# A decoder layer on one core: the attention heads of four batches as one chain of slots

## The chip, the cores and the metric

The kernel runs on one core of one Trainium2 chip. The metric is the device time of one execution in microseconds (us). The engines have names: PE is the matmul engine (PEld its weight loads), DVE the vector engine, ACT the scalar engine, POOL the GpSimd engine, SP the engine that issues all DMA transfers here.

## The reference

One pre-norm decoder layer in f32 on x of 4 batches x 512 rows x 512 columns, with a context of 4 x 512 x 256:

```python
x = x + attention(layernorm(x))          # 16 query heads of 128, one key head and one value head
x = x + cross(layernorm(x), context)     # softmax((ctx Wq + bq)(ctx Wk + bk)^T); out[l, m] = sum_n ln(x)[l, n] * prob[m, n]
x = x + ffn(layernorm(x))                # gate and up 512 -> 4096, gelu(gate) * up, down; weights are 4-bit codes with block scales
```

## The kernel before, in words

The program has two parts. The first (here: the attention) does the first two lines for each batch and begins the third; the second (the FFN) walks over 16 groups of 256 columns of the hidden layer. The change lies in the first part only; the code from `with ExitStack() as ffn` on is the same in both kernels.

**Precision.** A product is made of three matmuls (`mm3`): every operand is split into a high and a low half, `hi` by ACT and `lo` by DVE (for weights by POOL), and hi x hi, hi x lo and lo x hi are summed in one of eight PSUM banks. So each product is followed by an eviction on ACT and one on DVE before its bank is free. `ps_q` holds the queries and most other small products, `ps_pv` the product of probabilities and values, `ps_s[0]` and `ps_s[1]` the scores, `acc[0..3]` the projected output summed over heads.

**The pipeline of heads.** A batch has 16 heads and, as a 17th (`XH`), the softmax of the cross product. Each head has four tiles of 128 rows (j = 0 to 3), and each goes: scores (PE) -> `neg_max` (DVE) -> exponential (ACT) -> 1/sum (DVE) -> `prob` high half (ACT, here called the split) -> low half (DVE) -> DMA transpose of both halves to `turned` (issued by SP) -> product with the values, two slots later (PE) -> `at_hi`, `at_lo` -> projection, one slot later, added into `acc`. One step of the pipeline ("iteration" i before, "slot" s after) does, in four blocks j: queries of head i, scores of head i - 1, values product of head i - 3, projection of head i - 4, with two blocks of queries (j = 2, 3) and two of the values product (j = 0, 1). A full step has 48 matmuls of 128 x 512. `prob16` has two buffers, so the split of tile j waits for the transpose of tile j - 2 to land.

**Around the heads.** For each batch the normalised x is turned by PE into `hT` (items `LN1`), the context into `ctxT` (`CTX`), and keys (`KEY`), values (`VALT`) and the two cross operands (`XQ`, `XK`) are made. Before, iterations 2 to 19 of a batch drain the pipeline; then `first_heads` does at one place: items VALT, XQ and XK of the next batch, the second normalisation of this batch (16 PE transposes into `acc`, `l2T_hi`, `l2T_lo`), queries of heads 0 and 1, the cross product of this batch into `acc` (48 matmuls), and scores of head 0. At the third iteration four matmuls with `zeros` clear `acc`. `Fori` loops run over three batches and, inside, over heads in pairs; the last batch is written out. In its iterations 8 to 13 it also makes the first six weight units of the FFN (`unit_codes`, `load_columns`, `turn_codes`, `unit_weight`, `unit_hi`, `unit_lo`), and at its third iteration the block scales are written to DRAM and waited for (`keep_scales`).

The order on each engine is the order of the code; semaphores (`then_inc`, `wait_ge`) tie the engines together.

## Time and profile before

| | |
|---|---|
| median of 3 runs | 1940.22 us (1939.0 to 1940.3) |
| the profiled execution | 1939.4 us, its span 1937.6 us |
| busy over the span | PE 1863.5 us (96%), DVE 1245.3 (64%), ACT 795.5 (41%), POOL 328.2 (17%) |
| the first part | from the start to about 918 us |

A busy PE is one that has a matmul in flight; since matmuls overlap, and each lasts longer than its share of the pipe, the distance between starts is what a matmul costs. Idle time of an engine that nobody waits for costs nothing.

### The profile page before, as it was taken

Reading aid. Unit: us, or ns where it says so; the run is one execution under the profiler, and the core shown is the slowest. Engines: PE = TensorE matmul, PEld = TensorE weight load, DVE = VectorE, ACT = ScalarE, POOL = GpSimd, SP = SyncE. Lnnn points to the kernel's source line nnn. Section 1 sums busy time; section 2 is a strip of 40 time slices with the busy share of each in tenths; the row PEclk is TensorE's granted clock in tenths of the full one; section 3 lists DMA queues with packets and bytes.
Section 4 is the critical chain, followed back from the end, with each engine's and each line's share of the span. In section 5 each row is a group of like instructions: output and inputs, shape, how many; then the busy total and the mean of one; then the engine's idle time right before and its main releaser. Section 6 shows DMA issues by size and latency. Waiting matters only on the chain.

```text
span 1937.6 us, 27034 instructions
## 1 busy us (share of the span) xinstructions
PE 1863.5 (96%) x8320; PEld 1163.1 (60%) x8320; DVE 1245.3 (64%) x2511; ACT 795.5 (41%) x1499; POOL 328.2 (17%) x310
## 2 busy tenths in 40 slices
PE   6999989998999989888999999999999999999999
PEld 4667656766676657555555555555555555555555
DVE  5778877787878867676755555555555555555543
ACT  3777557773777556564322222222222222222221
POOL 2322222222222212221110111101101110111100
PEclk9999999999999999999999999999999999999999
DMA  7767457663676367873111211112111211121102
GB/s 179 159 143 143 88 121 145 143 135 71 145 148 143 88 128 142 133 131 75 49 49 49 58 44 50 50 51 60 38 49 49 65 35 49 50 61 39 50 19 87
DMA packets 436258, 170.06 MB, mean 88 GB/s; under 512 B 358120, under 2 KB 411112, under 8 KB 436200
## 3 DMA queue, kind: packets, MB, share of 16 engines
q1 hardware_dynamic: 436200, 169.42, 39.1%
q8 instruction: 21, 0.34, 0.1%
q14 instruction: 37, 0.30, 0.1%
HBM read 79.44 MB, written 4.98 MB: 44 GB/s over the span
## 4 chain that ended last, share of the span: by engine, by line
PE 52%; DVE 0%; issue 0%; ACT 0%
PE bank L190 17%; PE bank L192 17%; PE bank L191 17%; PE bank L390 0%; DVE x L1517 0%; DVE act_buf L1502 0%; DVE inter_lo L1510 0%; ACT inter_hi L1455 0%
## 5 line engine op out<-in xcount | busy, mean ns | idle before, releaser
L1445 ACT ACTIVATE act_buf<-bank,row_now 128x512 f32<-128x512 f32 x128 | 87.9, 687 | 477.0 <-PE bank L192 477.0
L1127 DVE SCALAR_TENSOR_TENSOR prob<-prob,rinv 128x512 f16<-128x512 f32 x272 | 236.4, 869 | 64.7 <-ACT prob L961 63.8
L961 ACT ACTIVATE prob<-prob,rinv 128x512 f16<-128x512 f32 x272 | 196.1, 721 | 132.6 <-DMA turned<-prob 66.1
L362 POOL TENSOR_TENSOR dq_w<-dq_turned,scale_cols 128x512 f32<-128x512 f16 x90 | 105.7, 1175 | 828.3 <-DMA dq_turned<-dq_codes 787.0
L951 ACT ACTIVATE prob<-bank,neg_max 128x512 f32<-128x512 f32 x272 | 186.0, 684 | 96.2 <-DVE neg_max L1133 90.3
L190 PE MATMUL bank<-wd_hi,inter_hi 128*128 128x512 f32 x512 | 224.6, 439 | 0.8 <-DVE x L1517 0.8
L1502 DVE SCALAR_TENSOR_TENSOR act_buf<-bank,row_now,act_buf 128x512 f32<-128x512 f32 x128 | 95.9, 750 | 189.7 <-PE bank L192 189.7
L1455 ACT ACTIVATE inter_hi<-act_buf 128x512 fp32r<-128x512 f32 x128 | 80.9, 632 | 303.6 <-DVE act_buf L1502 303.6
L1133 DVE TENSOR_REDUCE neg_max<-bank 128x1 f32<-128x512 f32 x272 | 186.4, 685 | 23.9 <-PE bank L192 20.5
L192 PE MATMUL bank<-wd_hi,inter_lo 128*128 128x512 f32 x512 | 200.3, 391 | 0.0
L191 PE MATMUL bank<-wd_lo,inter_hi 128*128 128x512 f32 x512 | 198.9, 389 | 0.0
L190 PE MATMUL bank<-h3T_hi,wg_hi 128*128 128x512 f16 x512 | 195.4, 382 | 0.0
L191 PE MATMUL bank<-h3T_lo,wg_hi 128*128 128x512 f16 x512 | 194.0, 379 | 0.0
L192 PE MATMUL bank<-h3T_hi,wg_lo 128*128 128x512 f16 x512 | 194.0, 379 | 0.0
L190 PE MATMUL bank<-h3T_hi,wu_hi 128*128 128x512 f16 x512 | 194.0, 379 | 0.0
L191 PE MATMUL bank<-h3T_lo,wu_hi 128*128 128x512 f16 x512 | 194.0, 379 | 0.0
L192 PE MATMUL bank<-h3T_hi,wu_lo 128*128 128x512 f16 x512 | 194.0, 379 | 0.0
L1517 DVE TENSOR_TENSOR x<-bank,x 128x512 f32<-128x512 f32 x256 | 170.1, 686 | 8.4 <-PE bank L192 8.3
L190 PE MATMUL bank<-kT_hi,q_hi 128*128 128x512 f32 x256 | 127.6, 498 | 34.7 <-ACT prob L951 23.7
L1510 DVE TENSOR_TENSOR inter_lo<-act_buf,inter_hi 128x512 fp32r<-128x512 f32 x128 | 88.7, 693 | 94.4 <-ACT inter_hi L1455 94.4
L683 POOL TENSOR_TENSOR wo_lo<-wo_st,wo_hi 128x512 fp32r<-128x512 f32 x64 | 82.8, 1294 | 298.8 <-ACT wo_hi L1011 298.8
L676 POOL TENSOR_TENSOR wq_lo<-wq_st,wq_hi 128x512 fp32r<-128x512 f32 x64 | 81.5, 1276 | 276.1 <-ACT wq_hi L971 276.1
(158 smaller groups left out, 3413.0 us busy)
## 6 DMA issues: line engine op xcount, KB each, us to landing
scale_cols<-scales_T SPq DMA_DIRECT2D x96, 256.0 KB
wq_st<-in_L_attn_Wq_dram SPq DMA_DIRECT2D x64, 256.0 KB, 3.1
wo_st<-in_L_attn_Wo_dram SPq DMA_DIRECT2D x64, 256.0 KB, 3.0
turned<-prob SPq DMA_TRANSPOSE x272, 3.1
x<-in_x_dram SPq DMA_DIRECT2D x4, 1024.0 KB, 9.7
packed<-L_ffn_gate_W_packed_dram SPq DMA_DIRECT2D x16, 256.0 KB, 2.9
packed<-n_L_ffn_up_W_packed_dram SPq DMA_DIRECT2D x16, 256.0 KB, 3.0
packed<-L_ffn_down_W_packed_dram SPq DMA_DIRECT2D x16, 256.0 KB, 4.1
```

The lines of the kernel that those rows point to most:

```text
L190: pe.matmul(bank, w[0], m[0], start=start, stop=False, skip_group_check=True)
L191: pe.matmul(bank, w[0], m[1], start=False, stop=False, skip_group_check=True)
L192: return pe.matmul(bank, w[1], m[0], start=False, stop=stop, skip_group_check=True)
L362: ins = pool.tensor_tensor(dq[2][n % 2], dq[1][n % 2], scale_cols[:, n % 3, :], ALU.mult)
L951: act.activation(prob[:, j % 2, :], ps_s[j % 2][:], ACT.Exp, bias=neg_max[:, p, j:j + 1], accum_out=rsum[:, p, j:j + 1]).then_inc(exp_made, 1)
L961: act.activation(prob16[:, j % 2, 0, :], prob[:, j % 2, :], ACT.Copy, scale=rinv14[:, p, j:j + 1]).then_inc(p_hi16_made, 1)
L1127: dve.scalar_tensor_tensor(out=prob16[:, j % 2, 1, :], in0=prob[:, j % 2, :], scalar=rinv14[:, p, j:j + 1], in1=prob16[:, j % 2, 0, :], op ...
L1133: dve.tensor_reduce(neg_max[:, p, j:j + 1], ps_s[j % 2][:], AX.X, ALU.max, negate=True)\
L1445: act.activation(act_buf[n][:], product_banks(g, b, n)[0][:], ACT.Gelu_apprx_tanh, scale=row_now[:, gp, n, 0:1]).then_inc(gelu_made, 1)
L1502: dve.scalar_tensor_tensor(out=act_buf[n][:], in0=product_banks(g, b, n)[1][:], scalar=row_now[:, gp, n, 1:2], in1=act_buf[n][:], op0=ALU. ...
L1510: dve.tensor_tensor(i[1][:, n, :], act_buf[n][:], f32(i[0][:, n, :]), ALU.subtract)\
L1517: dve.tensor_tensor(xt, bank_d[t % 2][:], xt, ALU.add).then_inc(down_added, 1)
```

## The change

Iterations and `first_heads` are replaced by one function `slot(b, s, first, last)` on each engine, with 17 slots for a batch and 20 for the last. `owner(b, s, lag, ...)` says whose head is due in a slot: when the lag reaches back over the start of a batch, it is a late head of the batch before. So the last heads of a batch run through slots 0 to 3 of the next one. The first batch's slots 0 to 13 are written out, a loop runs twice over 17 slots, and the rest is written out (`batches`); the inner loop over heads is gone.

- The items LN1 stand in slot 16 (one in each block), KEY, VALT, CTX, XQ, XK in slots 0 to 2 (`ITEM_AT`); most evictions stand one block later, behind that block's exponential (`EVICT_AT`); the two halves of the keys come another block later (`KEY_SPLIT`).
- The attention of the batch before is added to x in slot 3 (`add_attention`, with the statistics of the second normalisation); the first projection of a batch starts its sum itself, and `zeros` is gone.
- The second normalisation (not the last batch's) is made in slots 5 to 7 from rows: `hn` in slot 5, the halves in `l2_rows` in slots 6 and 7, and four DMA transposes to `l2T` (`turn_second_layernorm`) in the place of 16 PE transposes.
- The cross product goes through `ps_pv`, one tile in each of slots 8 to 11, and its probabilities are kept in `turned_cross` (the space of `h3T0`).
- x comes in tiles of 256 KB: the first batch's at the start, the next batch's in slots 4 to 7, and the context of the next batch in slot 4. Scales are prepared in slots 0 to 3 of the first batch and written to DRAM in its slots 9 to 11, one in each.

```diff
-    LOOP0, LOOP1 = 4, H - 2
+    SEAM = 14
+    CROSS_AT, L2_SPLIT, L3_AT = 8, 6, 9
+    L2_HALVES = {(6, 0): 0, (6, 1): 1, (7, 0): 2, (7, 1): 3}
+    L2_TURN = {(6, 2): 0, (6, 3): 1, (7, 2): 2, (7, 3): 3}
+    KEY_SPLIT = 10
...
-            ITEM_AT = {(H, 2): 0, (H, 3): 1, (H + 1, 2): 2, (H + 1, 3): 3, (H + 2, 0): CTX, (H + 2, 1): CTX + 1,
-                       (H + 2, 2): KEY}
-            ITEMS_AFTER = (VALT, XQ, XK)
-            ITEM_BANK = [ps_q] * 4 + [ps_s[0], ps_s[1], ps_q, ps_q, ps_s[0], ps_s[1]]
+            def owner(b, s, lag, heads, first):
+
+                h = s - lag
+                if h >= 0:
+                    return (b, h) if h < heads else None
+                h += H + 1
+                return (b - 1, h) if h < heads and not first else None
...
+            ITEM_AT = {(0, 0): KEY, (1, 0): VALT, (1, 3): CTX, (2, 0): CTX + 1, (2, 1): XQ, (2, 2): XK}
+            EVICT_AT = {(0, 1): KEY, (0, 2): KEY_SPLIT, (1, 1): VALT, (2, 0): CTX, (2, 1): CTX + 1, (2, 2): XQ, (2, 3): XK}
+            ITEM_BANK = [ps_q] * 6 + [ps_pv] * 4 + [ps_q]
...
+            def batches(engine, slot):
+
+                for s in range(SEAM):
+                    slot(0, s, True, False)
+                with engine.Fori(0, B - 2) as b:
+                    for s in range(SEAM, H + 1):
+                        slot(b, s, False, False)
+                    for s in range(SEAM):
+                        slot(b + 1, s, False, False)
+                for s in range(SEAM, H + 1):
+                    slot(B - 2, s, False, False)
+                for s in range(LAST + 1):
+                    slot(B - 1, s, False, True)
...
+                        if j == 2 and s == 4 and not last:
+                            sp.wait_ge(item_mm, START + b * ITEMS + CTX + 2)
+                            sp.dma_start(ctx_sb[:], ctx_dram[b + 1]).then_inc(ctx_loaded, 16)
+                        if j == 3 and 4 <= s < 4 + NT and not last:
+                            load_x(b + 1, s - 4, x_rest_loaded)
+                        if j == 3 and s in (9, 10, 11) and first:
+                            keep_scales(s - 9)
...
+                        if (s, j) in L2_TURN and not first:
+                            turn_second_layernorm(b - 1, L2_TURN[s, j])
...
+                        if j == 2 and not first and CROSS_AT <= s < CROSS_AT + NT:
+                            pe.wait_ge(at_lo_made, START + b * H + s - 2)
+                            cross_product(b - 1, s - CROSS_AT, ps_pv, False)
...
+                        if s == 3 and j < 2 and not first:
+                            if j == 0:
+                                dve.wait_ge(bo_added, (b - 1) * NT + NT)
+                            add_attention(b - 1, 2 * j)
+                            add_attention(b - 1, 2 * j + 1)
+                        if s == 3 and j >= 2 and not first:
+                            dve.wait_ge(att_added, (b - 1) * NT + NT)
+                            hold(dve)
+                            layer_norm_stats(dve, stats_index(b - 1, 2), x_tile(b - 1), (2 * j - 4, 2 * j - 3))
...
+                    if s == 0 and first:
+                        prepare_rows()
```

How this moves the work, at three places. First DVE where one batch gives way to the next (`x<-bank,x` adds the attention to x, BN_STATS and BN_AGGR are the statistics, `hn` the normalised rows, `l2T_lo` the low half of the second normalisation). Before, all of it stands in one run, between the last and the first head:

```order
L1269 TENSOR_TENSOR x<-bank,x 128x512
L1273 REGISTER_ALU
L238 BN_STATS stats<-x 128x6 x4
L243 ISA
L244 ISA
L247 BN_AGGR mv<-stats 128x2 x4
L1060 REGISTER_ALU
L1064 TENSOR_SCALAR ctx_sb<-bank,bv 128x512
L250 REGISTER_ALU
L252 TENSOR_SCALAR hn<-x,mv,rstd 128x512 x4
L1200 SCALAR_TENSOR_TENSOR l2T_lo<-bank,l2T_hi 128x4x128 x4
```

Now slot 3, block 1, and the start of block 2 (`prob<-prob,rinv` is the low half of a tile of probabilities, `neg_max` the next tile's maximum):

```order
L1118 RECIPROCAL rinv<-rsum 128x1
L1120 TENSOR_SCALAR rinv<-rinv 128x1
L1204 SCALAR_TENSOR_TENSOR at_lo<-bank,v_back,at_hi 128x512
L1130 REGISTER_ALU
L1131 TENSOR_REDUCE neg_max<-bank 128x1
L1125 SCALAR_TENSOR_TENSOR prob<-prob,rinv 128x512
L1148 ISA
L1148 TENSOR_TENSOR x<-bank,x 128x512
L1147 REGISTER_ALU
L1148 ISA
L1148 TENSOR_TENSOR x<-bank,x 128x512
L1118 RECIPROCAL rinv<-rsum 128x1
```

The adds have moved between the tiles of head 2, two in each of blocks 0 and 1, and the statistics two in each of blocks 2 and 3.

Second, SP's queue. Before, two of a head's steps in mid-batch (`turned<-prob` are the transposes of probabilities, `wq_st` and `wo_st` the weights of a head):

```order
L582 DMA_TRANSPOSE turned<-prob 128x8x128 x3
L573 DMA wq_st<-in_L_attn_Wq_dram 128x4x128
L582 DMA_TRANSPOSE turned<-prob 128x8x128
L601 DMA wo_st<-in_L_attn_Wo_dram 128x512
L582 DMA_TRANSPOSE turned<-prob 128x8x128 x3
```

Now slot 6 of a middle batch, from its block 2 into slot 7:

```order
L595 DMA_TRANSPOSE turned<-prob 128x8x128
L602 DMA_TRANSPOSE l2T<-l_rows 128x8x128
L595 DMA_TRANSPOSE turned<-prob 128x8x128
L574 DMA x<-in_x_dram 128x512
L602 DMA_TRANSPOSE l2T<-l_rows 128x8x128
L595 DMA_TRANSPOSE turned<-prob 128x8x128
L579 DMA wq_st<-in_L_attn_Wq_dram 128x4x128
```

Two transposes of the second normalisation and a tile of x stand between the transposes of probabilities.

Third, PE. Before, the second normalisation's transposes and the queries of head 0 at the end of a batch (`bank<-ident,hn`; the cross product, 48 rows `bank<-turned,l2T`, follows):

```order
L873 ISA
L875 MATMUL bank<-ident,hn 128x128 x4
L873 REGISTER_ALU
L875 MATMUL bank<-ident,hn 128x128 x4
L873 REGISTER_ALU
L875 MATMUL bank<-ident,hn 128x128 x4
L873 REGISTER_ALU
L875 MATMUL bank<-ident,hn 128x128 x4
L771 REGISTER_ALU
L773 REGISTER_ALU
L190 MATMUL bank<-hT_hi,wq_hi 128x512
```

Now slot 8, the end of block 2: projection, then the last triple of one tile of the cross product (`h3T` is where `turned_cross` lies) is followed by the second half of the queries:

```order
L199 MATMUL bank<-h3T,l2T 128x512
L200 MATMUL bank<-h3T,l2T 128x512
L201 MATMUL bank<-h3T,l2T 128x512
L199 MATMUL bank<-hT_hi,wq_hi 128x512
L200 MATMUL bank<-hT_lo,wq_hi 128x512
L201 MATMUL bank<-hT_hi,wq_lo 128x512
```

The PE transposes are gone for three batches, and the cross product stands as 12 matmuls in each of four slots in mid-batch.

## Rows read from the trace of the kernel before

**Rows 1.** Windows cut at queries of head 4 and of head 15; columns as printed
```profile
core 0: us, PE busy (x) PEld busy (x) DVE busy (x) ACT busy (x) POOL busy (x), PEclk, DMA share, GB/s
0.00:69.91 69.91, 47.50 (x189) 34.25 (x190) 45.56 (x99) 32.92 (x63) 21.25 (x24) 0.95 0.77 177
69.91:190.92 121.01, 121.01 (x529) 85.55 (x528) 96.65 (x210) 88.76 (x177) 29.78 (x24) 1.00 0.69 143
190.92:285.06 94.14, 85.61 (x382) 58.22 (x381) 75.45 (x162) 52.12 (x105) 21.95 (x20) 0.96 0.52 104
285.06:406.03 120.97, 120.97 (x530) 85.63 (x529) 96.99 (x210) 89.78 (x178) 29.83 (x24) 1.00 0.69 143
406.03:499.46 93.43, 85.99 (x382) 58.50 (x381) 75.36 (x162) 51.86 (x105) 21.96 (x20) 0.96 0.51 104
...
620.43:719.90 99.47, 88.33 (x393) 58.27 (x392) 74.07 (x163) 52.86 (x108) 21.92 (x20) 0.97 0.51 109
719.90:859.60 139.70, 125.86 (x529) 83.77 (x528) 102.12 (x226) 89.08 (x180) 34.29 (x29) 1.00 0.80 139
859.60:1937.60 1078.00, 1067.26 (x4869) 613.26 (x4867) 582.22 (x1079) 248.24 (x412) 117.31 (x128) 1.00 0.18 52
```

**Rows 2.** Windows: nine full steps in mid-batch, and five steps with weight units
```profile
300.00:400.00 100.00, 100.00 (x438) 70.89 (x437) 79.09 (x166) 73.45 (x145) 23.09 (x18) 1.00 0.70 142
778.58:850.85 72.27, 59.28 (x241) 37.36 (x240) 50.20 (x116) 42.96 (x87) 18.88 (x16) 1.00 0.85 137
```

**Rows 3.** Timeline of PE: 16 transposes and what follows; two heads' first queries
```profile
235.83 2.03 PE L875 MATMUL bank<-ident,hn 128*128 128x128 f32 x16 [0.59 <-DVE hn L252]
...
237.62 0.48 PE L190 MATMUL bank<-hT_hi,wq_hi 128*128 128x512 f32 x1
...
307.05 0.39 PE L190 MATMUL bank<-hT_hi,wq_hi 128*128 128x512 f32 x1
...
318.05 0.39 PE L190 MATMUL bank<-hT_hi,wq_hi 128*128 128x512 f32 x1
```

**Rows 4.** Timelines of ACT and PE, and a window, where the loop over batches turns
```profile
258.45 0.72 ACT L961 ACTIVATE prob<-prob,rinv 128x512 f16<-128x512 f32 x1 [1.77 <-DVE rinv L1122]
261.27 0.69 ACT L951 ACTIVATE prob<-bank,neg_max 128x512 f32<-128x512 f32 x1 [2.09 <-issue]
...
262.10 0.79 PE L190 MATMUL bank<-kT_hi,q_hi 128*128 128x512 f32 x1 [3.52 <-ACT prob L951]
...
262.00:264.00 2.00, 1.90 (x5) 1.52 (x6) 1.62 (x4) 1.95 (x5) 1.36 (x2) 0.50 1.07 186
```

**Rows 5.** Timeline of ACT: first and last of nine successive splits after a seam
```profile
278.43 0.72 ACT L961 ACTIVATE prob<-prob,rinv 128x512 f16<-128x512 f32 x1 [0.32 <-DMA turned<-prob]
...
298.28 0.72 ACT L961 ACTIVATE prob<-prob,rinv 128x512 f16<-128x512 f32 x1
```

**Rows 6.** DMA issues from 286 to 406 us: size, count, median us to landing
```profile
wq_st<-in_L_attn_Wq_dram SPq DMA_DIRECT2D x11, 256.0 KB, 3.3
wo_st<-in_L_attn_Wo_dram SPq DMA_DIRECT2D x11, 256.0 KB, 3.0
turned<-prob SPq DMA_TRANSPOSE x45, 3.1
```

**Rows 7.** DMA issues from 778.58 to 850.85 us, with weight units
```profile
scale_cols<-scales_T SPq DMA_DIRECT2D x5, 256.0 KB
turned<-prob SPq DMA_TRANSPOSE x20, 3.7
hn<-hn SPq DMA_TRANSPOSE x5, 5.4
```

**Rows 8.** Timeline of DVE: adds of attention, statistics, normalised rows
```profile
227.75 2.76 DVE L1269 TENSOR_TENSOR x<-bank,x 128x512 f32 x4
230.64 2.47 DVE L238 BATCH_NORM_STATS2 stats<-x 128x6 f32 x4
...
197.97 1.91 DVE L252 TENSOR_SCALAR hn<-x,mv,rstd 128x512 f32 x4
```

**Rows 9.** Waits of SP over the span, and of PE up to 930 us
```profile
SPq L582 <- DMA scales_T<-scale_cols: 7.1, 1, 7.1
...
PE bank L190 <- DMA turned<-prob: 5.9, 2, 4.9
```

**Rows 10.** Timelines at the start: statistics on DVE, keys and first scores on PE
```profile
6.41 2.47 DVE L238 BATCH_NORM_STATS2 stats<-x 128x6 f32<-128x512 f32 x4 [3.72 <-DMA x<-in_x_dram]
...
18.93 0.47 PE L190 MATMUL bank<-hT_hi,wkv_hi 128*128 128x512 f32 x1 [1.04 <-DVE hT_lo L1074]
...
33.08 0.50 PE L190 MATMUL bank<-kT_hi,q_hi 128*128 128x512 f32 x1 [1.64 <-DVE q_lo L1138]
```

More of the change, by code:

```diff
@@ L649, in _ @@
+                load_scales()
                 for b in range(B):
-                    batch(b, b < B - 1)
+                    for s in range(LAST + 1 if b == B - 1 else H + 1):
+                        slot(b, s, b == 0, b == B - 1)
             @blk.gpsimd
@@ L715, in _ @@
-                batches(pool, batch)
+                query_weights_lo(0, 0)
+                batches(pool, slot)
+                layer_norm_rstd(pool, stats_index(B - 1, 2, False))
             @blk.tensor
@@ L1051, in _ @@
-                batches(act, batch)
+                        if j == 2 and last and 0 <= s - 1 - UNIT0 < UNITS:
+                            unit_hi(act, hn_dq, first_sets, 0, s - 1 - UNIT0, ORDER[s - 1 - UNIT0])
+                        if last and s >= H and l3_at(s, j) is not None:
+                            l3_hi_tile(act, 0, l3_at(s, j), ps_q)
+                        tile = owner(b, s, 2 if j == 0 else 1, H + 1, first)
+                        if tile:
+                            exponentials(*tile, (j - 1) % NT)
@@ new lines, in slot @@
+                        if tile:
+                            split_hi(*tile, (j - 1) % NT)
+                        if (s, j) in L2_HALVES and not first:
+                            second_layernorm_hi(b - 1, L2_HALVES[s, j])
+                act.wait_ge(kv_loaded, 32)
+                act.activation(wkv_p[0][:], wkv, ACT.Copy).then_inc(once_hi, 1)
+                query_weights_hi(0, 0)
+                for n in range(NT):
+                    item_hi_part(0, n, acc[n])
+                act.wait_ge(once_mm, 1)
@@ new lines, in _ @@
+                act.activation(xwT[0].rearrange("p a c d -> p (a c d)"), ps_pv[:], ACT.Copy).then_inc(once_hi, 1)
+                act.wait_ge(small_loaded, 16 * SMALL_LOADS)
+                batches(act, slot)
+                b = B - 1
+                for t in range(NT):
+                    act.wait_ge(l2_mm, START + t + 1)
+                    act.activation(l2T[:, t, 0:KC, :], acc[t][:].rearrange("p (c n) -> p c n", c=KC),
+                                   ACT.Copy, scale=H_SCALE).then_inc(l2_hi, 1)
@@ L1292, in _ @@
-                batches(dve, batch)
+                dve.wait_ge(small_loaded, 16 * SMALL_LOADS)
+                batches(dve, slot)
+                b = B - 1
+                dve.wait_ge(bo_added, b * NT + NT)
+                for t in range(NT):
+                    add_attention(b, t)
+                dve.wait_ge(att_added, b * NT + NT)
+                hold(dve)
+                n = stats_index(b, 2, False)
+                layer_norm_stats(dve, n, x_tile(b))
+                layer_norm_aggregate(dve, n)
```

943 lines of the change are left out of this document (436 added, 507 removed).

## The prediction

> **What bounds the kernel now.** I read the windows by stage first [rows 1]. The cuts are the first queries of head 4 and of head 15, so that each batch gives a long run in mid-batch and a seam, in which the last heads drain and the next batch's operands are made. A mid-batch run lasts 121.0 us and PE is busy in all of it; the nine steps from 300 to 400 us show the same, with DVE and ACT at 79 and 73 of 100 us [rows 2]. So mid-batch is bound by PE: head to head takes 11.00 us for 48 matmuls [rows 3], 0.2292 us each. The seams take 94.1, 93.4 and 99.5 us, and there PE idles 7.4 to 11 us and the mean clock is 0.96 [rows 1]. Counted from the order of PE's instructions, a seam has 340 matmuls (60 queries, 72 scores, 60 values, 60 projections, 24 keys and values, 12 for the cross operands, 48 cross products, 4 with zeros) and 40 transposes. At 0.2292 and at 0.112 us (16 transposes from 235.83 to 237.62 us, [rows 3]) these are 77.9 + 4.5 = 82.4 us. So 11.7 us of a seam are lost. Part of that is the turn of the loop: ACT is late by 2.09 us that no row releases, PE idles 3.52 us for it, and the window behind it runs at clock 0.50, the 1.2 GHz level [rows 4]. A mean clock of 0.96 over 94.1 us is 3.8 us in all.
>
> Two things stand close behind PE in mid-batch. Nine successive splits, so eight tiles, the first released by the transpose of two tiles before, take 298.28 - 278.43 = 19.85 us, 9.93 per head [rows 5]; this chain of split, DMA and split runs just under PE's 11.0. And SP's DMA: in 121 us 67 issues hold 0.69 of the engines [rows 1, 6], 0.69 x 121 / 67 = 1.25 us each. Where weight units add transfers, a step lasts 72.27 / 5 = 14.45 us at DMA share 0.85, PE is idle in 2.6 us of it, and a transpose lands after 3.7 instead of 3.1 us [rows 2, 6, 7].
>
> **The seam after.** From queries of head 15 to queries of head 4 there are now six slots (15, 16, 0 to 3), in matmuls 48 + 36 + 60 + 60 + 48 + 36 = 288, and 24 transposes: the 48 cross products move to mid-batch, the 4 with zeros and 16 transposes are gone. That is 66.0 + 2.7 = 68.7 us. To it come waits that the hand-written order still has; one pass over a bank costs 0.69 us on DVE (2.76 for four) [rows 8] and 0.69 to 0.72 on ACT [rows 4].
> - Slot 16 and 0: four LN1 items go through one bank, each behind maximum, exponential, high half, low half: 4 x 0.69 = 2.76 us, against 2.51 of PE in a mean block (9 matmuls and 4 transposes). 4 x 0.25 = 1.0 us.
> - Slot 2: CTX+1, XQ and XK follow each other in `ps_pv`. Each link is exponential, high half and low half, 2.07 us, against six other matmuls, 1.38. 3 x 0.7 = 2.1 us; with no cover 6.2.
> - Slot 3: DVE has its 97.0 / 11 = 8.8 us of a full step, and 2.76 + 2.47 of adds and statistics: 14.0 us, while PE has 36 matmuls, 8.25. The 5.8 us of difference are the largest danger. PE can run about one tile (2.75 us) ahead, which leaves 3.1, and slot 4 gives DVE 2.2 back, which leaves 0.9; I take 2.0. What is queued behind the adds on DVE is the low half of a head's probabilities, its transpose, and the values product of a slot later.
> - Hand-overs: the nearest row gives 0.13 us (230.51 to 230.64, [rows 8]); for 14 of them 1.8 us.
>
> Together 6.9 us, so 75.6 us a seam. Bounds: 2 us if the links hide, and 1.0 + 6.2 + 5.8 + 1.8 = 14.8 if nothing does, and 3.8 more if the clock falls again. The loop's turn is gone from the seams; one stays, in mid-batch of the second batch.
>
> **Mid-batch after.** The first batch's run keeps 121.0, plus 0.5 for x and context loads. The second gains the cross product of the first, 48 x 0.2292 = 11.0 us in slots 8 to 11, which nothing hides as PE is full there. `ps_pv` must be added into x (0.69 us) before the values product takes it; PE has other matmuls in that block, so I count 0.2 for each of four, 0.8 (0 to 2.8). `hn` in slot 5 costs DVE 1.91 [rows 8], which the 2.2 us of slack there hide; the halves in slots 6 and 7, two bank-sized passes a slot, also.
>
> In slots 4 to 7 SP issues four tiles of x, a context of 512 KB and four transposes of the second normalisation, 10 units of 1.25 = 12.5 us. Slots 4, 6 and 7 each then have 9 units, 11.3 us against PE's 11.0. What stands behind them in the queue are transposes of probabilities, and for these ACT's splits wait, and then PE. The price: unit steps have 0.85 x 14.45 = 12.3 us of DMA against 0.69 x 11.0 = 7.6, so 4.7 more made a step 3.45 longer, 0.73 per us. By that 12.5 cost 9.2; less the slack 4 x (11.0 - 9.93) = 4.3 they cost 4.9. At its other end the cost is zero, since in mid-batch PE is busy throughout. I take 3 us, as the share stays about 1 and the units' transfers are of an unlike kind. SP's new waits (for `l2_lo`, for scales) are for work of a block or more earlier; if one is late, the next transposes of probabilities are late by as much.
>
> So the second batch's run is 121.0 + 11.0 + 0.8 + 3 + 2 (the loop's turn, [rows 4]) = 137.8, the third's 135.8. In the last one slots 8 to 11 are mostly unit steps: their idle 2.6 us nearly hold the 12 cross matmuls (2.75). From 139.7 I add 0.8, 0.5 for four l2 transposes, and 2 for imperfect cover: 143 (to 151 if little hides). The write of the scales stood in the third seam, with a wait of 7.1 us on SP and of 4.9 on PE behind it [rows 9], 5 to 6 us more than the other seams; it goes to slots 9 to 11 of the first batch, where nobody waits: 4 or 5 units over three slots whose slack holds about three, nothing counted, at most 2.
>
> **The start.** x in tiles lets all but the last tile's statistics run while x lands: 3/4 of 2.47 = 1.9 us [rows 10]. Cross weights and biases no longer stand ahead on ACT and DVE; I take 2.2 more, so keys at 14.8 instead of 18.93. Scores no longer wait for values, context, XQ and XK: 24 matmuls and four evictions, 5.5 + 2.8, give 23.1 instead of 33.08. Then 132 matmuls, 20 transposes, the waits of a seam and 2.5 for the scales on ACT: 30.3 + 2.2 + 6.9 + 2.5, so 65 instead of 69.9 (62 to 70).
>
> **The sum.** 65 + 121.5 + 75.6 + 137.8 + 75.6 + 135.8 + 75.6 + 143 + the unchanged 1078.0 [rows 1] = 1907.9 us of span; with the 1.8 us outside it 1909.7, against 1939.4 of the profiled execution. That execution lies 0.8 under the median of the runs, so on the median's scale 1910.5.
>
> **A rule against it.** All these transfers stand in SP's one queue; with wq and wo between them, a transpose lands after 3.1 us [rows 6], about 2.5 times its 1.25 us share. If each of the 30 extra units (6, 10, 10 and 4 in the four batches) delayed the probabilities by its whole 1.25 us, with no slack to take it, this would cost 37.5 us where I count 0.5 + 3 + 3 + 0.5 = 7: +30.5, 1941. The Trainium skill, "DMA: Bandwidth & Descriptors", section "Queues, rings and completion order", says that on each SDMA engine descriptors are consumed in ring order, and that SP has one such ring on each. By that rule 1941 would be the time; the trace of before doesn't decide it, since its mid-batch queue has room.
>
> **Rivals.**
> - Seams stay bound by DVE and the chains, with every link bare: 14.8 - 6.9 = +7.9 for each of three, 1934. For it: slot 3's 14.0 against 8.25. Against: PE's lead of a tile, and that the surplus is short. With the clock falling too, 1946 in the extreme.
> - Better cover: waits 2 us a seam, no DMA price, the start at 62: -14.7 - 7 - 3, at best 1886, more likely 1895. For it: PE is busy throughout mid-batch [rows 2], so DMA has cost nothing there so far.
> - In the last batch the cross product is not hidden: +8, 1918, inside the likeliest case.
> - The whole-unit queue of the paragraph above: 1941, no change.
> - The slower side: slots 4 to 7 become like the unit steps, because the split-transpose-split chain has only 1.07 us of slack a slot. 14 such slots (four in each of three batches, two in the last) at 3.45 are 48.3 instead of 7: +41, 1952. Speaks for it: 11.3 us of DMA in a slot of 11.0. Against: unit steps carry 12.3, and among them a load of scale columns [rows 7], of which these slots have none. It decides from (1939.4 - 1909.7 + 7) / 14 = 2.6 us a slot.
>
> **How the numbers follow.** The likeliest, 1900 to 1922, gets 0.50; better cover, under 1900, 0.15; bare seams and their mixtures, 1922 to 1936, 0.20; the queue in order, 1936 to 1944, 0.06; slower, over 1944, 0.09. About 0.2%, 3.9 us, is about what a measurement of this kernel can tell from no change, so faster has 0.85. The range takes the first group, two thirds of the second and nearly all of the third: 1895 to 1934; over and under it remain about 0.2.
>
> **What would show it.** Right: seams of some 76 us with no window at clock 0.50; slots 8 to 11 of middle batches at 13.8 us; short PE waits in slot 2 (for the context's and XQ's evictions) and slot 3 (for ACT's `prob`, itself behind DVE's adds); first queries of head 4 at 65; the FFN's 1078 unchanged. Wrong: slots 4 to 7 above 12 us with transposes landing after 4 us or more; slot 3 above 12; unit steps above 16; or more waits of ACT for `turned` in the seams than in mid-batch.

## The result and the profile after

The changed kernel takes 1929.49 us (median of 4 runs, 1927.3 to 1930.2) against 1940.26 us before: ratio 0.9944, interval 0.9927 to 0.9961. It is faster, by 10.8 us where 29.7 were forecast. The time lies inside the range given, but the gain is little more than a third of the forecast.

The windows of the profile after, with the cuts of [rows 1] (first queries of head 4 and of head 15; columns as there):

```profile
0.00:67.84 67.84, 48.06 (x196) 35.05 (x197) 44.90 (x97) 34.54 (x66) 15.84 (x20) 0.92 0.65 126
67.84:192.67 124.83, 121.98 (x529) 85.32 (x528) 92.58 (x208) 86.68 (x177) 35.05 (x27) 1.00 0.81 157
192.67:270.53 77.86, 70.77 (x314) 49.74 (x312) 63.84 (x139) 50.39 (x101) 14.11 (x11) 1.00 0.61 122
270.53:411.48 140.95, 134.31 (x577) 89.37 (x576) 103.26 (x232) 89.28 (x182) 37.39 (x32) 1.00 0.72 147
411.48:489.48 78.00, 70.99 (x314) 49.72 (x312) 64.01 (x140) 50.72 (x101) 14.11 (x11) 1.00 0.59 122
489.48:626.14 136.66, 133.02 (x577) 89.75 (x576) 103.08 (x235) 90.10 (x182) 37.21 (x32) 1.00 0.73 145
626.14:703.48 77.34, 70.80 (x313) 49.80 (x312) 62.27 (x136) 50.19 (x100) 14.12 (x11) 1.00 0.59 122
703.48:849.56 146.08, 136.71 (x577) 90.28 (x576) 111.31 (x256) 93.36 (x189) 43.57 (x38) 0.99 0.84 141
849.56:1928.00 1078.44, 1067.54 (x4869) 613.28 (x4867) 582.33 (x1076) 247.44 (x409) 117.89 (x128) 1.00 0.18 52
sum 1928.00, PE 1854.19 PEld 1152.31 DVE 1227.60 ACT 792.69 POOL 329.29; mean PE 206.02 PEld 128.03 DVE 136.40 ACT 88.08 POOL 36.59
```

Two readings. First, the seams gave 16.3, 15.4 and 22.1 us, 53.8 in all, and the start 2.1; the four runs took back 3.8, 20.0, 15.7 and 6.4. Second, take busy from length in each window: PE idled 74.1 us before and 73.8 after. PE's busy time fell by 1863.5 - 1854.2 = 9.3 us; the work that is gone counts 9.0 (16 matmuls with zeros and 48 transposes, 16 x 0.2292 + 48 x 0.112 = 9.0). So in this profile the change earned about the work it removed and no idle time. That split is not firm: busy time also holds what PE loses at half clock, and in a second profile of the same kernel (below) busy time is 4.8 us and idle time 4.0 us under those of the kernel before. In the seams idle went from 27.1 to 20.6 us, at the start from 22.4 to 19.8, in the last batch from 13.8 to 9.4; but the runs of the first three batches, which had none, now have 2.85, 6.64 and 3.64.

Where PE waits in a seam, and where in the run behind it (engine, line, what it waited for: us in total, times, longest):

```profile
PE bank L781 <- DVE wd_lo L1078: 2.6, 1, 2.6
PE bank L762 <- DVE hT_lo L1071: 1.8, 2, 1.2
PE bank L199 <- DVE q_lo L1136: 1.1, 2, 0.9
PE bank L199 <- POOL wo_lo L723: 1.0, 1, 1.0
PE bank L199 <- DVE wd_lo L1078: 0.6, 1, 0.6
```

```profile
PE bank L199 <- ACT prob L966: 2.4, 2, 1.5
PE bank L199 <- DVE x L1153: 1.5, 4, 0.4
PE bank L199 <- DVE q_lo L1136: 1.4, 3, 0.8
PE bank L199 <- issue: 0.7, 1, 0.7
PE bank L199 <- DMA l2T<-l_rows: 0.5, 1, 0.5
```

The first group is 192.67 to 270.53 us: `wd_lo` is where `ctxT` lies, so 2.6 + 0.6 us go to the chain CTX, CTX+1, XQ in slot 2, 1.8 to LN1, 2.1 to the end of slot 3. The second is 270.53 to 411.48 us: not one large wait but six kinds of small ones (here the first five), among them the add of the cross product four times (`x` of L1153) and the transposes of the second normalisation. The longest, 1.5 us for `prob`, stands at the turn of the loop, and 1.1 of the 1.4 us for `q_lo` stand in slots 4 and 5. In such a run of the kernel before PE was busy throughout [rows 1, 2].

### The profile page after: what moved, and what is told of

Read it like the earlier page. It is cut to its first block, busy times and chain, and to the rows that moved or that the text cites. A ratio compares the mean times of both kernels' runs of the same rounds, so it can differ in the third digit from the quotient of the medians.

```text
span 1928.0 us, 25931 instructions
## 1 busy us (share of the span) xinstructions
PE 1854.2 (96%) x8256; PEld 1152.3 (60%) x8256; DVE 1227.6 (64%) x2510; ACT 792.7 (41%) x1499; POOL 329.3 (17%) x310
## 4 chain that ended last, share of the span: by engine, by line
PE 53%; DVE 0%; issue 0%; ACT 0%
PE bank L199 18%; PE bank L201 17%; PE bank L200 17%; PE bank L400 0%; DVE x L1513 0%; DVE act_buf L1498 0%; DVE inter_lo L1506 0%; ACT inter_hi L1451 0%
## 5 line engine op out<-in xcount | busy, mean ns | idle before, releaser
L1125 DVE SCALAR_TENSOR_TENSOR prob<-prob,rinv 128x512 f16<-128x512 f32 x272 | 224.5, 825 | 75.7 <-ACT prob L976 74.8
L199 PE MATMUL bank<-h3T_hi,wg_hi 128*128 128x512 f16 x384 | 146.5, 382 | 0.0
L200 PE MATMUL bank<-h3T_lo,wg_hi 128*128 128x512 f16 x384 | 145.5, 379 | 0.0
L201 PE MATMUL bank<-h3T_hi,wg_lo 128*128 128x512 f16 x384 | 145.5, 379 | 0.0
L199 PE MATMUL bank<-h3T_hi,wu_hi 128*128 128x512 f16 x384 | 145.5, 379 | 0.0
L200 PE MATMUL bank<-h3T_lo,wu_hi 128*128 128x512 f16 x384 | 145.5, 379 | 0.0
L201 PE MATMUL bank<-h3T_hi,wu_lo 128*128 128x512 f16 x384 | 145.5, 379 | 0.0
L199 PE MATMUL bank<-kT_hi,q_hi 128*128 128x512 f32 x256 | 125.2, 489 | 19.9 <-DVE q_lo L1136 11.3
```

Source lines behind the costliest of these rows:

```text
L199: pe.matmul(bank, w[0], m[0], start=start, stop=False, skip_group_check=True)
L200: pe.matmul(bank, w[0], m[1], start=False, stop=False, skip_group_check=True)
L201: return pe.matmul(bank, w[1], m[0], start=False, stop=stop, skip_group_check=True)
L1125: dve.scalar_tensor_tensor(out=prob16[:, j % 2, 1, :], in0=prob[:, j % 2, :], scalar=rinv14[:, h % 2, j:j + 1], in1=prob16[:, j % 2, 0, :] ...
```

## The experiments

Each is the changed kernel with the edit shown; times are medians, and stages are read from one profile of each as above. A profile is one execution, up to 4.6 us from its kernel's median, and the changed kernel itself varies between profiles: the run once more tells by how much, so it stands first. "Slot 5" in a time means the distance from the first queries of head 5 to those of head 6, worked out from the traces.

**The changed kernel again.** 

> The changed kernel once more, unaltered. Its first profile has 146.1 us for the last batch's run, where kernels that change nothing there have 142 to 144.5. If that is spread from one execution to the next, this profile has another value for this run by over 1 us while the other stages repeat within 1 us; if it belongs to the kernel, it is 146 again.

1929.65 us. The last batch's run, the first seam and the sum of this profile:

```profile
705.91:850.27 144.36, 135.85 (x577) 88.78 (x576) 110.39 (x252) 91.59 (x185) 43.59 (x38) 1.00 0.84 143
192.55:272.21 79.66, 73.20 (x313) 51.96 (x312) 63.61 (x139) 50.30 (x101) 14.10 (x11) 0.96 0.58 119
sum 1928.87, PE 1858.72 PEld 1155.59 DVE 1229.56 ACT 791.39 POOL 329.17; mean PE 206.52 PEld 128.40 DVE 136.62 ACT 87.93 POOL 36.57
```

The last run is 1.7 us shorter, the seam 1.8 longer and at clock 0.96 in place of 1.00. So the first sentence of the expectation holds for the last batch, but other stages spread too: a seam or a last run can be read to about 2 us in one profile, the middle runs to about 0.8 by these two. More profiles widen that: kernels whose last run is alike have 141.5 to 146.1 us for it, and one that changes nothing in mid-batch (CTX+1 in another bank, below) has a second run of 138.7. So an edit's effect is better read from the slots that it touches than from a whole run.

### What stands ahead in SP's queue

**Transposes a block earlier.**

```diff
-    L2_TURN = {(6, 2): 0, (6, 3): 1, (7, 2): 2, (7, 3): 3}
+    L2_TURN = {(6, 1): 0, (6, 2): 1, (7, 1): 2, (7, 2): 3}
```

> Only the four transposes of the second normalisation are issued one block earlier in SP's queue, ahead of the next transpose of probabilities and the tile of x; the same transfers, the same slots. Queue-order theory: in slot 7 ACT waits 1.7 us for l2T because that transpose stood behind others in SP's queue, and PE pays 1.4 us for it there and 0.5 to 0.9 us in slot 8; then the run of the second batch falls from 140.95 to about 139, the third from 136.66 to about 135.5, the last from 146.08 to about 145, in all -3 to -5 us. Amount theory (the DMA engines are simply too full in slots 4 to 7): no change, within 0.5 us in each run.

1923.8 us, -5.7. The run of the second batch:

```profile
270.46:408.94 138.48, 133.29 (x577) 89.60 (x576) 102.22 (x232) 89.61 (x182) 37.25 (x32) 1.00 0.77 149
```

The three runs fall by 2.5, 1.4 and 1.9 us, and not all of it is the edit's. Slots 7 and 8 together take 25.9 and 26.2 us in the second and third batch, in place of 27.4 and 27.2 (26.6 and 27.3 in the second profile): 0.7 to 1.5 us a batch. The last batch's 1.9 lies in slots 5, 11 and 14, within its spread. In the changed kernel ACT's timeline has, in slot 7, this row (start, length, and in brackets the idle time before it and its releaser), which the earlier issue does away with:

```profile
309.36 0.63 ACT L1002 ACTIVATE l_rows<-hn 128x512 f16<-128x512 f32 x1 [1.70 <-DMA l2T<-l_rows]
```

The share of DMA time even rose, from 0.72 to 0.77. The same bytes in the same slots cost less, so this part of their cost was their place in the queue.

**x in other slots.**

```diff
-                        if j == 3 and 4 <= s < 4 + NT and not last:
-                            load_x(b + 1, s - 4, x_rest_loaded)
+                        if j == 3 and 8 <= s < 8 + NT and not last:
+                            load_x(b + 1, s - 8, x_rest_loaded)
```

> The next batch's four tiles of x are loaded in slots 8 to 11 instead of 4 to 7; everything else as in the changed kernel. Amount theory: slots 4 to 7 of the second and third batch, now 47.6 and 46.1 us, come close to 44 (-2 to -3.5 us each), and slots 8 to 11 pay nothing because they last 14.1 us. Queue-order theory: the l2 transposes stay where they are, so slots 4 to 7 gain at most 1 us, and the first batch, whose slots 4 to 7 already take 11.0 us each with x in them, gains nothing; its slots 9 to 11, where the scales are written, get longer by 1 to 2 us.

1925.5 us, -4.0; the second and third runs 137.97 and 134.81 (-3.0, -1.9), the first 126.83 (+2.0, of which 1.8 stand in slot 14, where the loop is entered and the edit moves nothing). Slots 4 to 7 gained 1.0 and 0.8 us only; slot 8, in which the cross product had waited for `l2T`, 0.6 and 1.1; the second run's other 1.3 stand in slot 13, at the loop's turn. So most of what the edit itself gained is again an l2 transpose that came sooner, since a tile of x no longer stood ahead of it. In the first batch, which has x and context in slots 4 to 7 but no l2 transposes, each of these slots takes 11.0 us, and 11.0 without x: x alone costs nothing.

Both edits leave slot 5 long: 12.4 and 12.1 us in the second and third batch of the changed kernel, 12.2 and 11.7 with the transposes earlier, 12.0 and 11.7 with x later, but 11.0 in the first batch, which has no second normalisation. PE waits there for the low half of the queries, and on DVE that stands behind a pass of `hn`:

```profile
288.37 1.51 DVE L1163 TENSOR_SCALAR hn<-x,mv,rstd 128x512 f32 x1
290.08 0.75 DVE L1136 SCALAR_TENSOR_TENSOR q_lo<-bank,bq,q_hi 128x512 fp32r<-128x512 f32 x1
290.96 0.49 PE L199 MATMUL bank<-kT_hi,q_hi 128*128 128x512 f32 x1 [0.82 <-DVE q_lo L1136]
```

This is read from the trace and not shown by a run: none moves `hn`, and earlier in this slot DVE itself waits 1.3 us for ACT's splits.

**The scales elsewhere, and in another form.**

```diff
-                        if j == 3 and s in (9, 10, 11) and first:
-                            keep_scales(s - 9)
+                        if j == 3 and s in (14, 15, 16) and first:
+                            keep_scales(s - 14)
```

> The three writes of the block scales go from slots 9 to 11 of the first batch to its slots 14 to 16. If these writes made that batch's run 3.8 us longer than eleven steps of 11.0, the run falls from 124.83 to 121 to 122, and the seam (DMA share 0.61 there) stays within 1 us of 77.86: -3 us in all. If any place of the writes delays the transposes behind them alike, what the run gains the next slots pay: no change in all, within 1 us.

1930.05 us, no change. The run of the first batch is 121.06, and in this profile, of the slowest of the four executions (1934.35 us), the seam pays it back twice:

```profile
189.54:275.40 85.86, 75.39 (x314) 52.76 (x313) 62.53 (x136) 49.76 (x100) 14.17 (x11) 0.94 0.61 119
```

Second form:

```diff
-                        if j == 3 and s in (9, 10, 11) and first:
-                            keep_scales(s - 9)
+                        if j in (1, 3) and 8 <= s <= 13 and first:
+                            keep_scales((s - 8) // 2, (s - 8) % 2 * 2 + j // 2)
...
+                    rows = slice(q * P // 4, (q + 1) * P // 4)
...
+                    sp.dma_start(kept, scale_cols[rows, n, :]).then_inc(scales_kept, 16)
```

> Each of the three writes of the block scales (256 KB, in slots 9 to 11 of the first batch) is split into four of 32 rows, two in each of slots 8 to 13. In the changed kernel the first two writes, whose leading dimension is 4, have only 3 to 5 packets in flight for about 5 us each (41 GB/s from 133 to 136 us), the third 16 or more, and the transposes queued behind the first two land after 6.9 and 6.4 us. If the form of the write is the cause, pieces are spread over the engines, transposes land within 4 us and the first run falls from 124.83 to 121 to 121.8. If the 768 KB to DRAM cost their time in any form, the run stays above 123.5.

1923.1 us, and the first batch's run is that of [rows 1] again, within 0.05 us, with PE busy throughout:

```profile
68.54:189.50 120.96, 120.96 (x529) 85.61 (x528) 94.19 (x209) 87.99 (x177) 35.03 (x27) 1.00 0.78 162
```

So the form of the write was the cause. The edit also spreads the writes over six slots, but the third write, which has 128 rows, went whole in the changed kernel too and cost 0.4 us in its slot (nothing in the second profile), where the first two cost 1.4 and 2.1. Two windows of the changed kernel, in the first write and in the third:

```profile
133.00:136.00 3.00, 3.00 (x15) 2.42 (x14) 2.52 (x7) 2.31 (x5) 0.00 (x0) 1.00 0.27 41
161.00:162.00 1.00, 1.00 (x6) 0.82 (x5) 0.10 (x1) 0.18 (x1) 0.00 (x0) 1.00 1.13 361
```

The last two columns are the share of 16 DMA engines and GB/s: 0.27 x 16 = 4.3 engines at work for the first write, whose destination is ordered as 4 x 32 x 512, and all of them for the third, 128 x 512. The Trainium skill, "DMA: Bandwidth & Descriptors", section "Why a DMA increments its semaphore by 16 and not by 1", says that the number of engines is the largest up to 16 that divides the slowest dimension of both sides; for 4 and 128 that is 4, and the rows agree. The share goes with the form; the rate does not follow from it alone, since in the kernel before, where nothing else was queued, the same writes moved 106 GB/s at a like share:

```profile
705.00:708.00 3.00, 2.77 (x10) 1.72 (x10) 0.94 (x4) 0.70 (x3) 1.28 (x1) 1.00 0.31 106
```

### The loop

**Written out on all engines, on PE alone, on DVE and ACT alone.**

```diff
-                with engine.Fori(0, B - 2) as b:
-                    for s in range(SEAM, H + 1):
-                        slot(b, s, False, False)
...
+                for b in range(B):
+                    for s in range(LAST + 1 if b == B - 1 else H + 1):
+                        slot(b, s, b == 0 and s < SEAM, b == B - 1)
```

> The loop over the second and third batch is written out; the order of work on every engine is the same. If the turn of the loop is what makes slots 12 to 14 of the second batch 36.2 us long (12.5 + 12.5 + 11.2 where the third has 33.0), the second batch's run falls from 140.95 by about 3 us and everything else stays. If written-out code costs its own fetches at other places, as much or more comes back as gaps that no row releases, spread over the seams and runs of all batches: no change or slower.

> The loop is written out in PE's program alone; the other engines keep it. Writing it out everywhere took 5.2 us off the second batch's run (3.2 around the turn, 0.28 in each of slots 8 to 11). If PE's own turn and its own register arithmetic before waits are the price, this kernel has nearly all of it: run of the second batch about 136, slots 8 to 11 at 13.85. If ACT and DVE are late at the turn and PE only waits for them, the run stays above 139 and slots 8 to 11 at 14.13.

> The loop is written out on DVE and ACT alone; PE, POOL and SP as in the changed kernel. If ACT's and DVE's turn and register arithmetic are the price, the second batch's run falls from 140.95 to about 136 and slots 8 to 11 to 13.85, where PE waits for DVE's add. If PE's own are, it stays above 139.

1918.2, 1922.6 and 1924.8 us (-11.3, -7.0, -4.8). The distance in us from one head's first queries to the next, second batch, from slot 8 on, worked out from the traces:

```
slot               8      9     10     11     12     13     14
changed        14.75  14.13  14.12  14.15  10.98  13.69  11.53
all            14.57  13.85  13.85  13.85  11.00  10.99  11.00
PE alone       14.27  13.84  13.85  13.85  11.00  12.72  11.46
DVE and ACT    15.02  14.13  14.12  14.12  11.00  12.15  11.00
```

(The expectation has the sum of slots 12 to 14 right, 36.2, and its parts wrong.) Both theories hold, for different parts. The 0.28 us in slots 9 to 11 goes with PE's program alone; what differs in it there is that batch numbers are constants and no registers have to be computed before a wait. Whether that or the loop's code in another way costs it, no run shows, and it is paid only while PE waits for the add: with the add first (below) these slots take 13.61 us with the loop as without it. The turn costs 3.2 us: slots 12 to 14 take 36.2 us, and 33.0 without the loop. Written out on DVE and ACT they take 34.2, on PE 35.2; but the other kernels that keep the loop have 34.9 to 38.8, so how the 3.2 divide is not settled. The forecast had 2 us for the turn and nothing for the slots. The last batch's run, which stands outside the loop in any case, is 141.46 in the first of these: 4.6 us less than in the first profile and 2.9 less than in the second, for a cause that stays open.

### The cross product

**A quarter of it.** Three quarters of the sum are left out, for the first three batches.

```diff
-                    for c in range(KC):
+                    chunks = KC if last else 1
+                    for c in range(chunks):
```

> The cross product of the first three batches sums one of its four parts (3 matmuls a slot instead of 12 in slots 8 to 11; three quarters of that sum are left out), with the same waits, evictions and adds. If the cross product is on PE's path and not hidden, the runs of the second and third batch lose 36 x 0.2292 = 8.3 us each (to 132.7 and 128.4). In the last batch, where weight units share these slots: if its matmuls are hidden there, as forecast, the run stays at 146.1 within 1 us; if PE is what ends last in those slots too, it loses up to 8 us.

1911.5 us. Second and last run:

```profile
270.05:400.98 130.93, 125.97 (x541) 85.99 (x540) 103.03 (x232) 89.42 (x182) 37.25 (x32) 1.00 0.79 158
687.82:830.79 142.97, 128.68 (x542) 86.72 (x540) 110.96 (x255) 93.00 (x188) 43.68 (x38) 0.99 0.81 144
```

The middle runs lose 10.0 and 7.3 us for 36 matmuls (8.3 expected), and slots 9 to 11 take 12.2 us in place of 14.1: on PE's path. The last run lies inside the 141.5 to 146.1 us that kernels with the whole cross product have: no loss can be told from spread there, where 8.3 could be. So the unit steps do hide most of the cross product's matmuls, as forecast.

**Its add first on DVE.**

```diff
+                        if j == 3 and not first and CROSS_AT <= s < CROSS_AT + NT:
+                            add_cross(b - 1, s - CROSS_AT, ps_pv)
                         tile = owner(b, s, 2 if j == 0 else 1, H + 1, first)
                         if tile:
                             inverse_sum(*tile, (j - 1) % NT)
...
-                        if j == 3 and not first and CROSS_AT <= s < CROSS_AT + NT:
-                            add_cross(b - 1, s - CROSS_AT, ps_pv)
```

> On DVE the add of a cross tile stands first in its block, before the 1/sum and the low half of the queries, so ps_pv is free about 1.5 us earlier. If PE's wait of 0.4 to 0.5 us for this add in each of slots 8 to 11 is a matter of DVE's order, these slots go from 14.13 to 13.75 and the runs of the second and third batch fall by 1.5 us each. If the later 1/sum delays ACT's split and with it the transposes by as much, the wait moves from the add to the queries and the slots stay at 14.1 or grow.

1923.2 us, -6.3. Slots 9 to 11 take 13.61 us in place of 14.13, below the 13.75 of my count; the second run is 137.19, the third 135.18 (-3.8, -1.5; slots 8 to 11 alone -2.3 and -2.0). The order on DVE was the cause, and the 1/sum did not suffer from it.

### The seam

**CTX+1 in another bank.**

```diff
-            ITEM_BANK = [ps_q] * 6 + [ps_pv] * 4 + [ps_q]
+            ITEM_BANK = [ps_q] * 6 + [ps_pv, ps_q, ps_pv, ps_pv] + [ps_q]
...
-                            pe.wait_ge(item_lo, split_count(b, n - 1))
+                            pe.wait_ge(q_lo_made, START + b * H + 2)
...
+                        if h == 2:
+                            pe.wait_ge(item_lo, split_count(b, CTX + 1))
```

> The second half of the context is transposed into ps_q instead of ps_pv, so that it need not wait for the eviction of the first half; the same work, the same blocks. If the bank is the cause of PE's wait of 2.4 to 2.6 us in slot 2 (one in each batch's start), each seam falls by 1.5 to 2.5 us from 77.3 to 78.0, and the start as much: -6 to -9 us in all. If the exponentials' chain is what ends last there, the wait moves to the next item (XQ, now 0.6 us) and the seam gains under 0.7 us.

1930.6 us, no change; the seams are 79.2, 79.6 and 78.9, in the fastest of seven executions (1925.98 us). The first row of PE's waits in the seam is now:

```profile
PE bank L199 <- DVE wd_lo L1080: 3.0, 1, 3.0
```

The wait for CTX (2.6) is gone and XQ's has grown from 0.6 to 3.0. My theory, that the shared bank is the cause, fell: XQ needs both halves of the context, and the eviction of the second comes no sooner.

**Evictions before the exponential.**

```diff
                         tile = owner(b, s, 2 if j == 0 else 1, H + 1, first)
-                        if tile:
-                            exponentials(*tile, (j - 1) % NT)
                         if evict_at(b, s, j, first, last):
                             ib, n = evict_at(b, s, j, first, last)
                             item_hi_part(ib, n, ITEM_BANK[n])
+                        if tile:
+                            exponentials(*tile, (j - 1) % NT)
```

and on DVE likewise `item_lo_part` before `inverse_sum`.

> Undoes one part of the change: the evictions of the items (LN1, keys, context, cross operands) stand before their block's exponential and 1/sum again, on ACT and on DVE. A second bank moved PE's wait in slot 2 from the context's item to XQ (3.0 us), so the eviction's place is suspected. If the place behind the exponential is the cause, the waits of 2.4, 0.6 (slot 2) and 1.8 us (LN1) of each seam fall to half or less: seams from 77.9 to about 75.5. If the exponential, now 1.3 us later in each such block, is what ends last, the waits move to the scores and the seams stay or grow by up to 3 us.

1922.4 us, -7.1. PE's waits in the first seam:

```profile
PE bank L781 <- DVE wd_lo L1078: 2.1, 1, 2.1
PE bank L199 <- DVE q_lo L1136: 1.1, 2, 0.8
PE bank L762 <- DVE hT_lo L1071: 1.0, 2, 0.6
```

LN1's waits go from 1.8 to 1.0, the context's from 2.6 to 2.1, and the 0.6 of XQ is gone: 1.9 us less; the seams are 77.1, 77.3 and 76.1, 0.75 to 1.25 less (the first two at clock 0.98). So the place behind the exponential is a part of the cause, less than half of the context's wait. For most of the rest the trace shows what it waits for. In the third batch ACT's half of that eviction is done 1.7 us before DVE begins its own, and DVE works without a gap: the split of the values (1.2 us) stands ahead of it.

```profile
457.43 0.48 DVE L1110 TENSOR_SCALAR v_rows<-hn,v_factor 128x512 f16<-128x512 f32 x1
457.95 0.75 DVE L1112 SCALAR_TENSOR_TENSOR v_rows<-hn,v_factor,v_rows 128x512 f16<-128x512 f32 x1
458.62 0.75 DVE L1078 TENSOR_TENSOR wd_lo<-bank,wd_hi 128x256 fp32r<-128x256 f32 x2
```

No run moves that split. Of the 7.1 us the seams explain 2.8; 3.7 lie in the last run (142.37), where the edit changes nothing.

**Items in mid-batch.**

```diff
-            ITEM_AT = {(0, 0): KEY, (1, 0): VALT, (1, 3): CTX, (2, 0): CTX + 1, (2, 1): XQ, (2, 2): XK}
+            ITEM_AT = {(0, 0): KEY, (1, 0): VALT, (4, 2): CTX, (5, 2): CTX + 1, (6, 2): XQ, (7, 2): XK}
...
```

> The items CTX, CTX+1, XQ and XK go from slots 1 and 2 to block 2 of slots 4 to 7, one each (12 matmuls and 8 transposes, 3.6 us of PE), evicted in block 3; the next batch's context is loaded in slot 6. If the seam's waits in slot 2 are the price of these links in a short slot, each seam falls by the work and the waits, 3.6 + 3.0 = 6.6 us, and each run grows by 3.6 plus about 0.4 a slot, 5.2: -1.4 us for each of four batches, -5.6 in all. If any item through ps_pv costs its chain of evictions anywhere, the runs grow by 7 us or more and the whole does not change.

1924.0 us, -5.5, as forecast, but otherwise made up: the start falls to 64.06 (-3.8) and the seams by 4.1, 3.8 and 2.1, less than 6.6; the four runs grow by 2.7, 3.6, 3.3 and 1.7, less than 5.2.

**Adds and statistics one to a block.**

```diff
-                        if s == 3 and j < 2 and not first:
...
+                            add_attention(b - 1, j)
+                        if s == 4 and not first:
...
+                            layer_norm_stats(dve, stats_index(b - 1, 2), x_tile(b - 1), (j,))
```

> The adds of the attention go one to each block of slot 3 instead of two to each of blocks 0 and 1, and the statistics one to each block of slot 4 instead of two to each of blocks 2 and 3 of slot 3. If DVE's 14.0 us in slot 3 are what makes it 12.2 us long (PE waits 1.0 us for wo_lo and 1.0 for q_lo at its end), the seams fall by 1 to 2 us each. If slot 4's DVE then ends last, what the seam gains the first step of the run pays: within 0.5 us of no change for each batch.

1926.5 us, -3.0. The distance from head 3's queries to head 4's falls from 12.2 to 10.6 us, so DVE was the limit in slot 3; the seams gain 1.8, 0.7 and 1.6, the runs lose 1.7, 1.2 and 0.4. Most of what the seam gains the run pays.

### Together

**Four edits** (l2 transposes earlier, no loop, cross add first, scales in pieces). 

> Four of the edits together: l2 transposes a block earlier, no loop, the cross add first in its block, and the scales in pieces. If the causes are separate, their gains add: against the changed kernel's 1929.5 us -5.7 (l2), -11 (no loop), -6 (cross add), -3 (pieces), less some 4 that the first three share in slots 8 to 11 and in the last batch: about 1908. If they are one slack seen four times, it stays at the best of them, 1918.

1911.4 us, ratio to before 0.9852 (0.9835 to 0.9868). First run, second run, third run:

```profile
68.16:189.12 120.96, 120.96 (x530) 85.64 (x528) 93.84 (x208) 87.26 (x176) 35.05 (x27) 1.00 0.82 162
266.47:399.56 133.09, 132.21 (x577) 89.75 (x576) 102.87 (x235) 90.48 (x183) 37.62 (x32) 1.00 0.78 155
477.75:610.44 132.69, 132.26 (x577) 89.76 (x576) 102.92 (x235) 90.41 (x183) 37.66 (x32) 1.00 0.76 149
```

Idle in these runs is 0, 0.88 and 0.43 us in place of 2.85, 6.64 and 3.64. The work is the same as in the changed kernel, and 15.7 us of the gain stand in these three runs, so most of the missing 19 us lay in order, form and the loop; another 4.5 stand in the last run (141.60), whose spread is open. That the whole comes near the 1910.5 forecast is partly luck: the seams take 77.4 to 78.2 us, not 75.6, and the start 68.2, not 65, while the runs lie under their forecasts. Alone the four gave 5.7 + 11.3 + 6.3 + 6.4 = 29.7; together they give 18.1, since the last run's 1.9 to 4.6 us stand in each and slots 8 to 11 are shared.

**With evictions before the exponential.** 

> The four edits of the combined kernel, and the evictions of the items before their block's exponential and 1/sum. Alone that took 0.75 to 1.25 us off each seam, as PE's waits for LN1 fell from 1.8 to 1.0 us and for the context from 2.6 to 2.1. If it adds up, seams fall from 77.4 to 78.2 to about 76.8 and the whole to 1907 to 1909. If the seam's waits are set by the chain of exponentials once the rest is quicker, there is no change, 1911.

1905.7 us, ratio 0.9829 (0.9812 to 0.9845), the fastest here; seams of 76.98, 76.75 and 76.98. The seams give 3.0 of the 5.7 us: it adds up.

## Why the prediction was wrong

Its direction was right, and each stage moved the way it said. Its size was not: the terms of the sum, against the windows after, were each too small.

| term | forecast | measured |
|---|---|---|
| start | 65 | 67.8 |
| first run | 121.5 | 124.8 |
| seams | 75.6 each | 77.9, 78.0, 77.3 |
| second run | 137.8 | 141.0 |
| third run | 135.8 | 136.7 |
| last run | 143 | 146.1 |
| FFN | 1078.0 | 1078.4 |

The misses are 2.8 + 3.3 + 6.4 + 3.2 + 0.9 + 3.1 + 0.4 = 20 us. The steps behind them:

- **"It goes to slots 9 to 11 of the first batch, where nobody waits ... nothing counted, at most 2."** Failed. 3.8 us: from the queries of head 10 on, the distances from head to head are 12.35, 13.05 and 11.38 in place of 11.0. I took the three writes for 4 or 5 units of 1.25 us, the price of transfers over 16 engines; two of the three ran on four. The wait of 7.1 us on SP in [rows 9] was for the same writes and could have been read as their price.
- **"I take 3 us, as the share stays about 1"** for the transfers of slots 4 to 7. The size was near (3.6 and 2.1 us in these slots), by luck, and the mechanism wrong: not the amount, but in slot 7 l2 transposes behind a tile of x and a transpose that SP itself still waited for, and ACT's l2 halves waiting for their two buffers. By "A rule against it" each extra unit would have cost 1.25 us; ring order as such cost nothing where the first batch had six units in those slots.
- **"`hn` in slot 5 costs DVE 1.91 [rows 8], which the 2.2 us of slack there hide".** Slot 5 took 12.4 and 12.1 us in place of 11.0, so 1.4 of the 3.6 us and 1.1 of the 2.1 stand there, with PE waiting 0.8 for `q_lo` behind DVE. That points to `hn`, which the forecast took as hidden; no run has shown it.
- **"I count 0.2 for each of four, 0.8"** for the cross add. Measured 0.4 above 13.75 in each of slots 9 to 11, all of which goes when the add stands first on DVE (13.61), and 0.28 when the loop is written out; and 1.0 and 1.5 in slot 8, of which 0.5 and 0.9 are PE's wait for `l2T`, which I had not priced.
- **"2 (the loop's turn)."** 3.2. The 2 were read from one engine's row of the old turn [rows 4]; which engines hold the new one is not settled.
- **"Together 6.9 us"** of waits in a seam. 77.86 - 68.7 = 9.2. Slot 2: 2.1 forecast, 3.2 measured; the links were priced, and the split of the values ahead of them on DVE was not. LN1: 1.0 and 1.8. Slot 3: 2.0 and 2.1, right, DVE being its limit as said; that the run pays most of it back was not seen.
- **"Keys at 14.8 ... 23.1"** at the start. Keys came at 15.69, and first scores at 25.98. PE, after a wait of 1.7 us, ran the keys at clock 0.50, the 1.2 GHz level, which the forecast left out (the start spreads from 66.2 to 68.6 us in kernels that are alike there):

```profile
16.50:19.50 3.00, 3.00 (x8) 2.31 (x7) 0.00 (x0) 0.00 (x0) 0.04 (x1) 0.50 0.75 74
```

- **Right:** the 11 us of cross product on PE's path in the second and third run, most of it hidden under the weight units, the FFN unchanged. That no window at half clock stands in these three seams was luck: in the second profile their clocks are 0.96, 0.98 and 0.98. The rival of bare seams had the right total (1922 to 1936) for other reasons: of the 7.9 us that it adds to each seam, the seams took 1.7 to 2.4.
- **Its signs of being wrong:** slots 5 and 7 of the second batch (12.4 and 12.6 us) and slot 3 (12.2) came out above 12; transposes landing after 4 us or more (the median in these slots is 3.5) and unit steps above 16 (at most 15.7) did not come.

What is common to the misses: I priced each new wait by the best case of the order, and gave PE's idle time in mid-batch as nearly nothing because it had been zero. In this order, in which PE had no slack, most of the new waits cost some tenths of a microsecond each. Open are the spread of the last run (141 to 146 us in kernels that are alike there), how the loop's price divides among the engines, and what `hn` in slot 5 and the split of the values in slot 2 cost by themselves.

## What to carry to other kernels

Before summing gains by stage, split each stage's length into busy and idle: a change that only moves work earns what it removes, and has to show where idle time goes. Where an in-order queue feeds the bound engine, price a transfer by what stands behind it and by its form, and give the add that frees a bank the first place in its block. Of two places for the same work take the one whose bound engine already waits for something else, as the unit steps here.

## Of the hardware

Of three writes of 256 KB the first, whose slowest dimension was 4, moved 41 GB/s at a DMA share of 0.27; the three cost PE 3.8 us, and nothing in pieces of 32 rows. In the kernel before the same writes moved 106 GB/s at a share of 0.31. A loop over two batches cost PE 0.28 us in each of three slots where it waited for an add, nothing there once that add came earlier, and 3.2 us at its one turn.
